# A recommender's top tower computed in four parts of 512, 256, 128 and 128 samples, three of them between the groups of the main loop

**Profiler page.** One profiled execution on the slowest core, in us unless ns is written; L12 is line 12 of the kernel. 1 busy time (PEld: TensorE's weight loads), 2 busy tenths in 40 slices (PEclk: granted clock), 3 DMA queues, 4 the chain that ended last, 5 costly groups with the idle time before them and its releaser, 6 DMA issues.

```text
span 673.6 us, 8608 instructions
## 1 busy us (share of the span) xinstructions
PE 610.6 (91%) x3130; PEld 259.2 (38%) x3130; DVE 588.0 (87%) x289; ACT 330.3 (49%) x579; POOL 441.8 (66%) x354
## 2 busy tenths in 40 slices
PE   6849676899999999999999999999999999999998
PEld 6724322233333333333333333333333333333453
DVE  5548919399999999999999999999999999999920
ACT  0304432455555555555556555665555555554512
POOL 7777773888888888887888788877841624220210
PEclk9989969799999999999999999999999999999999
DMA  9597138434744554446443744356444533100000
GB/s 296 155 284 233 8 68 298 137 122 104 223 141 144 140 191 130 134 161 199 145 145 131 232 145 144 130 149 215 138 136 109 213 125 132 63 1 0 2 1 0
DMA packets 49069, 93.05 MB, mean 138 GB/s; under 512 B 12753, under 2 KB 35745, under 8 KB 40706
## 3 DMA queue, kind: packets, MB, share of 16 engines
q1 hardware_dynamic: 41074, 90.38, 40.7%
q0 software_dynamic: 7584, 1.96, 3.1%
q10 hardware_dynamic: 368, 0.16, 0.1%
HBM read 82.75 MB, written 9.70 MB: 137 GB/s over the span
## 4 chain that ended last, share of the span: by engine, by line
DVE 55%; PE 20%; issue 8%; POOL 5%; DVEq 0%; POOLq 0%
DVE z L668 55%; PE acc_l L796 12%; POOL rows L398 3%; POOL z L453 2%; PE acc_l L781 2%; PE acc_l L807 1%; PE xk L759 1%; PE turned L817 1%; PE turned L759 1%; PE acc_l L759 1%; PE acc_l L747 0%; PE acc_l L748 0%; PE turned L747 0%; PE xk L902 0%; PE turned L748 0%
## 5 line engine op out<-in xcount | busy, mean ns | idle before, releaser
L668 DVE TENSOR_TENSOR z<-xb,xk 128x2048 f32<-128x2048 f32 x256 | 564.3, 2277 | 41.5 <-PE acc_l L796 18.5
L796 PE MATMUL acc_l<-z,w_sb 128*64 128x512 f32 x1920 | 443.3, 603 | 24.9 <-DVE z L668 24.8
L398 POOL DMA_INDIRECT rows<-tbl,ids_sb x224 | 217.0, 969 | 64.9 <-issue 63.5
L796 PEld LDWEIGHTS acc_l<-z,w_sb 128*64 128x64 f32 x1920 | 149.0, 138 | 275.5 <-issue 275.3
L453 POOL TENSOR_TENSOR z<-x,xb 128x2048 f32<-128x2048 f32 x29 | 132.1, 4556 | 73.9 <-DMA xb<-wheel 60.9
L519 ACT ACTIVATE xk<-r 32x512 f32<-32x512 f32 x256 | 151.6, 592 | 15.3 <-DVE z L668 11.5
L501 ACT ACTIVATE r<-acc_l 64x256 f32<-64x256 f32 x72 | 27.3, 379 | 209.4 <-PE acc_l L781 191.9
L781 PE MATMUL acc_l<-z,w_sb 128*64 128x256 f32 (+1 forms) x640 | 93.4, 405 | 25.7 <-POOL z L453 16.2
L781 PEld LDWEIGHTS acc_l<-z,w_sb 128*64 128x64 f32 (+1 forms) x640 | 50.4, 142 | 90.4 <-issue 59.5
L515 ACT ACTIVATE xk<-r 64x512 f32<-64x512 f32 x128 | 76.2, 596 | 6.1 <-DVE z L668 3.6
L413 POOL TENSOR_TENSOR zacc<-zacc,r 128x512 f32<-128x512 f32 (+1 forms) x32 | 41.0, 1280 | 47.6 <-ACT r L505 32.5
(11 more groups left out here) (62 smaller groups left out, 132.4 us busy)
## 6 DMA issues: line engine op xcount, KB each, us to landing
xb<-wheel SPq DMA_DIRECT2D x64, 1024.0 KB, 5.1
x<-wheel SPq DMA_DIRECT2D x124, 64.0 KB, 2.0
rows<-tbl,ids_sb POOLq DMA_INDIRECT x237
wheel<-lines SPq DMA_DIRECT2D x14, 160.0 KB, 2.9
wheel<-lines SPq DMA_DIRECT2D x7, 256.0 KB, 2.3
wheel<-lines SPq DMA_DIRECT2D x7, 224.0 KB, 3.1
wheel<-lines SPq DMA_DIRECT2D x8, 192.0 KB, 3.4
xb<-pack SPq DMA_DIRECT2D x1, 1152.0 KB
```

The costliest lines, as they stand in the source:

```text
L398: pool.indirect_dma_start(out=rows[:, tile % 2, n, :], out_offset=None, in_=tables[n], in_offset=bass.IndirectOffsetOnAxis(ap=ids_sb[:, n: ...
L668: nc.vector.tensor_tensor(z[:, n, g % 2, :, :], xb[:, s, v0:v0 + GROUP, :], xk[n][:, u, :].unsqueeze(1).broadcast_to([P128, GROUP, COLS]), ...
L796: last = nc.tensor.matmul(acc[bank][HID * n:HID * (n + 1), :], weights[n][:, k, :], z[:, n, g % 2, v, :], start=k == 0, stop=k == 2 * MT - 1)
```

**Starting point.**

| what | value |
|---|---|
| time, median of 3 (lowest to highest) | 672.45 us (671.23 to 674.35) |
| the profiled execution: its time, its span | 675.45 us, 673.6 us |
| busy: PE, DVE, ACT, POOL | 610.6 (91%), 588.0 (87%), 330.3 (49%), 441.8 us (66%) |
| DVE products of line 668 | x256, 564.3 us busy |
| DVE's last copy, idle before it | 25.3 us, until PE's line 902 |
| ACT `r<-acc_l` 64x256, mean | 379 ns |
| mean granted TensorE clock | 0.975, and 1.0 from 200 us on |

**Task.**

```python
e = jnp.stack([tbl_n[ids[:, n]] for n in range(32)], axis=1)      # (1024, 32, 16)
xk = e
for W in (W0, W1, W2):                                            # (32, hk, 64)
    xk = relu(einsum('bmd,bhd,mhk->bkd', e, xk, W))
    outs.append(sum(xk, axis=2))                                  # (1024, 64)
h = concatenate([concatenate(outs, 1), dense_ctx], axis=1)        # (1024, 208)
h = maximum(h @ W_top1 + b_top1, 0)                               # 208 -> 512
h = maximum(h @ W_top2 + b_top2, 0)                               # 512 -> 256
y = h @ W_top3                                                    # 256 -> 1
```

**Change tried.** The tower is cut by samples into chunks of 512, 256, 128 and 128. The first three run wholly inside the loop: `TOWER_AT` names for (step, group) which layer, chunk and part follows that group on TensorE. All of them use the bank `turned`, with 512 columns in use at a time, and ACT empties it at the head of its step. The transposes of tiles 6 and 7, which use that bank too, wait for the tower's part in it. Behind the loop only the last 128 samples are left: their first layer is split in two passes, of which only the second needs the sums of layer 3. For the last tile the last three sums of layer 3 (512, 256 and 128 columns) go from GpSimd to DVE. The result is stored in four pieces. `h1`, `h2` and `y_sb` get buffers of their own, and `ids_wide` moves into a slot of `xb`.

```diff
-TOWER1_IN_STEP = {PAIRS + 1: {3: 0}, PAIRS + 2: {1: 1}, PAIRS + 3: {3: 2}, PAIRS + 4: {1: 3}}
-HALF = BATCH // 2
+CHUNKS = [(0, 512, 4), (512, 256, 6), (768, P128, 7), (896, P128, 8)]
+H1_PARTS, H2_PARTS = [4, 2, 1, 4], [2, 1, 1, 2]
+TOWER_AT = {(22, 1): (1, 0, 0), (23, 1): (1, 0, 1), (24, 0): (1, 0, 2), (25, 1): (1, 0, 3), (26, 1): (2, 0, 0),
+            (27, 1): (2, 0, 1), (28, 0): (3, 0, 0), (30, 1): (1, 1, 0), (31, 1): (1, 1, 1), (32, 1): (2, 1, 0),
+            (33, 1): (3, 1, 0), (34, 1): (1, 2, 0), (35, 1): (2, 2, 0), (36, 1): (3, 2, 0)}
+TURN_AFTER_TOWER = {6: (1, 3), 7: (3, 1)}
...
             def step(tile, j):
                 p = PPT * tile + j
                 t1, t2 = p - 2, p - 4
+                for g in range(2):
+                    if (p, g) in TOWER_AT:
+                        if p == 22:
+                            act.wait_ge(tower_loaded, 16 * 7)
+                        tower_out(*TOWER_AT[p, g])
...
-            dve.wait_ge(y_done, 2)
-            nc.vector.tensor_copy(y_sb[:, HALF:BATCH], y_ps[1]).then_inc(y_ready, 1)
+            done = SUMS * (TILES - 1) + PPT - 2
+            dve.wait_ge(r_ready[2], PAIRS)
+            dve.wait_ge(summed[1], done)
+            nc.vector.tensor_tensor(zacc[1][:, :], zacc[1][:, :], r3[:, PPT - 1, :], ALU.add).then_inc(summed[1], 1)
+            dve.wait_ge(summed[1], done + 1)
+            nc.vector.tensor_tensor(zacc[1][:, 0:CHUNK], zacc[1][:, 0:CHUNK], zacc[1][:, CHUNK:COLS], ALU.add)\
+                .then_inc(summed[1], 1)
+            dve.wait_ge(summed[1], done + 2)
+            nc.vector.tensor_tensor(zsum[1][0:HID, bass.ts(TILES - 1, P128)], zacc[1][:, 0:P128], zacc[1][:, P128:CHUNK],
+                                    ALU.add).then_inc(summed[1], 1)
...
+                for i in range(min(at_once, M1)):
+                    m = at_once * part + i
+                    out = turned[:, width * i:width * (i + 1)]
+                    nc.tensor.matmul(out, wt1_sb[:, 0, P128 * m:P128 * (m + 1)], zsum[0][:, first:first + width],
+                                     start=True, stop=False)
+                    last = nc.tensor.matmul(out, wt1_sb[0:HID + DIM, 1, P128 * m:P128 * (m + 1)],
+                                            zsum[1][:, first:first + width], start=False, stop=True)
+                last.then_inc(h1_done, 1)
...
+                for i in range(min(at_once, M2)):
+                    m = at_once * part + i
                     for k in range(M1):
-                        pe.wait_ge(h1_ready, M1 * half + k + 1)
-                        last = nc.tensor.matmul(h2_ps[half][m], wt2_sb[:, k, P128 * m:P128 * (m + 1)],
-                                                h1[:, half, k, :], start=k == 0, stop=k == M1 - 1)
-                    last.then_inc(h2_done, 1)
+                        last = nc.tensor.matmul(turned[:, width * i:width * (i + 1)],
+                                                wt2_sb[:, k, P128 * m:P128 * (m + 1)], h1[:, k, 0:width],
+                                                start=k == 0, stop=k == M1 - 1)
+                last.then_inc(h2_done, 1)
...
-                    if g in tower1_parts(p):
-                        tower1(0, tower1_parts(p)[g])
+                    if (p, g) in TOWER_AT:
+                        tower(*TOWER_AT[p, g])
...
-            tower2(0)
+            c = len(CHUNKS) - 1
+            first, width, tiles = CHUNKS[c]
+            pe.wait_ge(summed[0], SUMS * TILES)
+            pe.wait_ge(y_ready, c)
+            pe.wait_ge(r_ready[0], PAIRS)
+            for n in range(2):
+                pe.wait_ge(z_ready[n], GROUPS * PAIRS)
             for m in range(M1):
-                tower1(1, m)
-            tower2(1)
-
+                nc.tensor.matmul(h1_last[m], wt1_sb[:, 0, P128 * m:P128 * (m + 1)], zsum[0][:, first:first + width],
+                                 start=True, stop=False)
+            pe.wait_ge(summed[1], SUMS * TILES)
+            for m in range(M1):
+                nc.tensor.matmul(h1_last[m], wt1_sb[0:HID + DIM, 1, P128 * m:P128 * (m + 1)],
+                                 zsum[1][:, first:first + width], start=False, stop=True).then_inc(h1_done, 1)
+            for k in range(M1):
+                pe.wait_ge(h1_ready, parts_to(H1_PARTS, c) + k + 1)
+                for m in range(M2):
+                    last = nc.tensor.matmul(h2_last[m], wt2_sb[:, k, P128 * m:P128 * (m + 1)], h1[:, k, 0:P128],
+                                            start=k == 0, stop=k == M1 - 1)
+                    if k == M1 - 1:
+                        last.then_inc(h2_done, 1)
...
```

More of the change, by code:

```diff
@@ L71 @@
 WARM_START, WARM_PICKED, WARM_LAYER2, WARM_STEP5 = 16, 20, 28, 12
-TOWER1_IN_STEP = {PAIRS + 1: {3: 0}, PAIRS + 2: {1: 1}, PAIRS + 3: {3: 2}, PAIRS + 4: {1: 3}}
-HALF = BATCH // 2
-H1_PAIR = 27
+CHUNKS = [(0, 512, 4), (512, 256, 6), (768, P128, 7), (896, P128, 8)]
[4 more added lines that the diff above has]
+TURN_AFTER_TOWER = {6: (1, 3), 7: (3, 1)}
 def field_order(sizes):
@@ L117, in build_program @@
         ids0_sb = sb("ids0_sb", [P128, FIELDS], I32)
-        ids_wide = sb("ids_wide", [P128, PICKED * P128], I32)
         ids_low = sb("ids_low", [P128, PICKED], I32)
@@ L127, in build_program @@
         z = sb("z", [P128, 2, 2, GROUP, COLS])
+        h1 = sb("h1", [P128, M1, COLS])
+        h2 = sb("h2", [P128, M2, COLS])
+        y_sb = sb("y_sb", [1, COLS])
         r12 = sb("r12", [P128, PPT, COLS])
@@ L168, in build_program @@
             .rearrange("p (d w) -> p d w", d=DPP)
-        h1 = xb[:, H1_PAIR % SLOTS, :, :].rearrange("p (half m) n -> p half m n", half=2)
-        h2 = z1[:, :, 0:M2, :]
-        y_sb = xb[0:1, 3, 0:2, :].rearrange("p h n -> p (h n)")
+        y_part = [rows4[0:1, :, :, :].rearrange("p d g m -> p (d g m)"), y_sb[:, 0:256], y_sb[:, 256:384],
+                  y_sb[:, 384:512]]
+        ids_wide = xb[:, SLOTS - 1, :, :].rearrange("p v n -> p (v n)")[:, 0:PICKED * P128].bitcast(I32)
         wheel = nc.dram_tensor("wheel", (2, PPT, WHEEL, COLS), F32, kind="Internal").ap()
@@ L185, in build_program @@
         x0_ps = acc[1][:, :]
[L186 to L189, removed]
+        h1_last = [turned[:, 0:P128], acc1[:, 0:P128], xk[0][:, 0, 0:P128], xk[0][:, 1, 0:P128]]
+        h2_last = [xk[1][:, 0, 0:P128], xk[1][:, 1, 0:P128]]
+        y_last = acc[0][0:1, 0:P128]
         ids_loaded = [sem(f"ids_loaded{c}") for c in range(PPT)]
@@ L247, in alone, with parts_to @@
             return in_range(p - 3) != in_range(p - 5)
-        def tower1_parts(p):
-            return TOWER1_IN_STEP.get(p, {}) if isinstance(p, int) else {}
+        def parts_to(parts, c):
+            return sum(parts[:c])
         def steps(step, first=0):
@@ L383, in _ @@
             steps(step)
-            sp.wait_ge(y_ready, 2)
-            sp.dma_start(y_out, y_sb).then_inc(y_stored, 16)
-            sp.wait_ge(y_stored, 16)
+            for c, (first, width, _) in enumerate(CHUNKS):
+                sp.wait_ge(y_ready, c + 1)
+                sp.dma_start(y_out[:, first:first + width], y_part[c][:, 0:width]).then_inc(y_stored, 16)
+            sp.wait_ge(y_stored, 16 * len(CHUNKS))
         @block.gpsimd
@@ L461, in step @@
                     i, jj = tile + (j - lag) // PPT, (j - lag) % PPT
-                    if not isinstance(i, int) or 0 <= i < TILES:
+                    if 0 <= i < TILES and (n, i, jj) != (1, TILES - 1, PPT - 1):
                         dim_sum(n, i, jj)
@@ L521, in spread, with tower_out @@
                 last.then_inc(xk_ready[n], 1)
[L523 to L531, removed]
+            def tower_out(layer, c, part):
+                first, width, _ = CHUNKS[c]
+                at_once = COLS // width
+                if layer == 1:
+                    act.wait_ge(h1_done, parts_to(H1_PARTS, c) + part + 1)
+                    for i in range(min(at_once, M1)):
+                        m = at_once * part + i
+                        last = nc.scalar.activation(h1[:, m, 0:width], turned[:, width * i:width * (i + 1)], ACT.Relu,
+                                                    bias=bt1_sb[:, m:m + 1])
+                    last.then_inc(h1_ready, 1)
+                elif layer == 2:
+                    act.wait_ge(h2_done, parts_to(H2_PARTS, c) + part + 1)
+                    for i in range(min(at_once, M2)):
+                        m = at_once * part + i
+                        last = nc.scalar.activation(h2[:, m, 0:width], turned[:, width * i:width * (i + 1)], ACT.Relu,
+                                                    bias=bt2_sb[:, m:m + 1])
+                    last.then_inc(h2_ready, 1)
+                else:
+                    act.wait_ge(y_done, c + 1)
+                    nc.scalar.activation(y_part[c][:, 0:width], turned[0:1, 0:width], ACT.Copy).then_inc(y_ready, 1)
             nc.scalar.preload_act_table(ACT.Relu)
@@ L552, in step @@
                     sort_rows(turn_in(p + 1))
[L553 to L556, removed]
                 t = p - 3
```

(100 more changed lines are left out.)

**Estimate beforehand.** It took DVE to bound steps 22 to 33 and TensorE alone the part behind the loop. Loop cost 14.5 less gains 17.4 gave -2.9 us, or 669.5, leaned to 669.0 us, range 664.5 to 673.5.

**Effect.** About level: a run takes 0.28% more time than it did.

The kernel with the change took 674.82 us in the median of 20 runs (672.94 to 676.55), the kernel before 672.77 us in 20 runs of its own. The ratio is 1.0028, with a 95% interval of 1.0017 to 1.0039: slower by about 2 us. The profiled execution took 674.85 us with a span of 673.1 us.

The account below looks back on a forecast made before the run.

Parts of the forecast that it names:

- What bounds the kernel: DVE sets the pace in steps 22 to 33, 17.6 us a step; behind the loop TensorE alone works.
- The tail: Behind the loop: about 7 us left in place of 23.4, a gain of 16.4 us.
- Steps 33 to 36: End of the loop: pieces of 1.92 us give way to smaller ones, a gain of about 1 us.
- The cost in the loop: Steps 22 to 32: pieces exceed what two buffers of z absorb, so DVE waits 0.7 to 2.4 us, 14.5 in all.
- its slack: TensorE's spare time in steps 22 to 33: 0.9 to 1.1 us a step, half that with a turn.
- The strongest way to the other side: Loop rival: each piece costs its full length, ACT's late reads delay xk; 23 us, time 678; chance of slower 0.11.

**Why the prediction was wrong.**

The main cause of the outcome: about 25 us of the tower's matmuls now run in steps 22 to 33 (before, 7.7 us of them ran in steps 33 to 36 and the rest behind the loop), and DVE, which sets the pace there, stood still for 19.4 us on their account. Behind the loop 16.9 us were won, and 0.8 in steps 34 to 36. The loop gave back more than that. The prediction had the kernel 2.9 us faster or a little more, with a range of 664.5 to 673.5 us; it came out 2.05 us slower, 1.3 us above that range. A time within 0.5% of the one before, as this is, had been given a chance of 0.39.

Some words for what follows. A step of the loop is eight DVE products `z`, two for each of four groups, 0 to 3. The groups take two sets of buffers in turn, so DVE can begin a group only when TensorE has used the one before the last. TensorE multiplies group by group, and between groups come the tiles of layer 1, in some steps a turn (transposes, about 0.6 us), and with the change a piece of the tower.

**What bounds the kernel: right.** DVE sets the pace of the loop at 17.6 us a step, and TensorE alone works behind it. With the tower's matmuls in the loop narrowed to 64 columns, which leaves most of the tower out for the first 896 samples, and all waits and ACT's reads kept, the kernel took 658.8 us, 16.0 below the change. So it is TensorE's time in the pieces that costs.

**The tail: right.** 7 us were forecast in place of 23.4, a gain of 16.4; it is 6.51, a gain of 16.9. The last sums on DVE are part of it: put back on GpSimd, the kernel took 676.9 us, 2.0 more. In the trace the part behind the loop grew by 2.4 us: 1.2 are the sums, and the second and third layer took 1.5 us longer at a granted TensorE clock that fell from 1.00 to 0.50 behind the longer wait, less 0.2 us for which the third layer no longer waited.

**Steps 33 to 36: right in size.** A gain of 1 us was forecast, from one wait of DVE of 1.51 us; the trace of before had three, of 0.61, 1.46 and 1.51 us. DVE's waits in steps 34 to 36 went from 3.58 to 3.38 us, and TensorE ended 2.02 instead of 2.65 us behind DVE's last product: together 0.8 us.

**The cost in the loop: mis-sized, and here the forecast failed.** The prediction summed 14.5 us; it is 19.38.

| steps | length of a piece, us | cost forecast | cost measured |
|---|---|---|---|
| 22, 23, 25 | 1.92 | 0.9 | 1.22 |
| 30, 31 | 1.92 | 0.7 | 1.23 |
| 26, 27, 32 | 3.63 to 3.65 | 2.4 | 2.93 to 2.95 |
| 24, 28 (with a turn) | 1.92, 1.81 | 1.6 | 2.15, 2.04 |
| 33 | 0.95 | 0 | 0.26 |

The prediction took the time that TensorE has to spare in a step, its slack, as 0.9 to 1.1 us, and let a piece use all of it (in steps 30 and 31 somewhat more, with a turn 0.3 us). This is the step that failed: 0.70 us was used, and in the two steps with a turn none. A small part of the miss, 0.4 us, is that the three pieces put at 3.5 us took 3.63 to 3.65, and 0.26 that the piece of step 33 was put at nothing.

The slack was there and more. With the same pieces placed one or two groups later, behind group 2, a piece outside the steps with a turn took up 1.31 us, the waits fell to 12.4 us and the kernel took 667.6 us, faster than before by 0.8%. But slack has a place. In the kernel before, TensorE's groups 2, 0 and 1 began like this:

```profile
461.68 3.65 PE L796 MATMUL acc_l<-z,w_sb 128*64 128x512 f32 x16 [0.16 <-DVE z L668]
...
470.46 3.65 PE L796 MATMUL acc_l<-z,w_sb 128*64 128x512 f32 x16
473.92 1.06 PE L781 MATMUL acc_l<-z,w_sb 128*64 128x256 f32 x8
474.86 3.65 PE L796 MATMUL acc_l<-z,w_sb 128*64 128x512 f32 x16
478.44 0.65 PE L781 MATMUL acc_l<-z,w_sb 32*64 32x256 f32 x4
```

Layer 1 (line 781) fills the gaps ahead of groups 0 and 1 and most of the one ahead of group 2, where 0.16 us is left; the largest, 0.74 us, lies between groups 2 and 3. A piece behind group 1 makes group 2 late. In step 22 after the change group 2 began 6.07 us after group 1 (401.75 to 407.82) instead of 4.39, so a piece of 1.92 us made it 1.68 us late: the small wait ahead of group 2 was used up, and the matmuls stood a little closer. DVE waited 1.22 us, so the two buffers of `z` hid 0.46 us of the lateness. Then DVE stopped, before TensorE's free stretch came. Once it had stopped, the free stretch was not needed any more, and the idle time came back: TensorE waited 0.46 to 0.50 us for DVE once in each of these steps, and 1.08 us in step 33. So 0.70 us was taken up, whatever the length. In steps 24 and 28 the piece lay behind group 0, with layer 1 and the turn still to come ahead of group 1; there it cost 0.23 us more than its length. That the place decides is shown by the run behind group 2; the split of the 0.70 us is read from the trace alone.

The Trainium skill, in "Perfetto Trace Analysis" under "Identifying Performance Opportunities", says that the same gap repeating on the engine that should be saturated can mean too little room for the next tile, for instance too few buffers. DVE had such gaps, of 1.2 to 2.95 us, one a step in ten of the steps. They came with the pieces, though, and grew with their length at the same two buffers; whether a third buffer of `z` would shorten them was not tried and is not shown.

**The strongest way to the other side: half right.** It had each piece cost its full length, 23 us in all, and ACT's late reads delay the spread rows (`xk`), for 678 us. The cost went most of that way, 19.4 us; the late reads show no part in it, for TensorE ended all eleven waits.

The sum by rows is 19.38 - 16.87 - 0.83 = +1.7 us, and the medians moved by 2.05. Between the same product of DVE early in the loop (at 139.75 us before and 137.13 after, 228 products from the end) and the end of the span the traces give 533.85 and 535.97 us, +2.1. The 0.4 us left over is no single wait: with the waits taken out, those 228 products took 503.1 us instead of 502.6. Why they did is open.

**What to carry to other kernels.**

Work moved into a second engine that is nearly full costs its length less what that engine can make up before the first engine's buffers run out. So read slack by where in the step it lies, not as a sum over the step, and put the piece right ahead of it. Two readings tell it: the gaps of the second engine with their positions, and how long before the first engine wants a buffer again the second has freed it (about half a microsecond here).

**What the runs showed of the hardware.**

- A matmul of 64 columns took as long as one of 128: the second layer for the samples 768 to 895, 16 f32 instructions with a weight load each, took 2.00 us with 64 columns and 2.05 us with 128, 0.12 to 0.13 us each. Eight with 512 columns took 3.63 us, 0.45 each.
- With the last sums on GpSimd, TensorE's granted clock fell from 2.4 to 1.2 GHz after the engine had been idle for 2.43 us at the kernel's end and busy again for some 1.6 us; with the sums on DVE and 1.27 us idle it did not fall. Each was profiled once, and what the engine did over the whole stretch differs a little between the two, so this is no threshold.
- Of TensorE's two busy shares, that of matmuls came nearer to the truth here. A step of the kernel before had 16.68 us of 17.70 busy with matmuls and 6.62 busy with weight loads, and the time that a piece could use without cost turned out to be 1.31 us of 17.6. The Trainium skill, in "Perfetto Trace Analysis" under "Identifying the Most-Contended Engine", holds matmul busy time a bad measure of how near TensorE is to its limit, and names the share of peak operations (MFU) and weight-load busy time instead. This case does not agree for weight loads: the 38% on the page of the profile before would have told of far more room than there was. MFU was not worked out here.
